# ScalarE's copy ahead of its products, and transposes between the halves of a multiplication, in a deformable convolution

**Profile.** The page is one execution under the profiler, slowest core; times in us unless marked ns, Lnnn a source line. Parts: engine busy times, 40 slices in busy tenths (PEclk is TensorE's granted clock), DMA queues, the critical chain, the costliest instruction groups (busy, mean ns, idle before and its releaser), DMA issues.

```text
span 3927.4 us, 63754 instructions
## 1 busy us (share of the span) xinstructions
PE 3551.4 (90%) x14742; PEld 2228.5 (57%) x14742; DVE 3189.0 (81%) x8651; ACT 2249.3 (57%) x4286; POOL 2739.7 (70%) x2600
## 2 busy tenths in 40 slices
PE   8789999999999989999999999998999888888888
PEld 5456555655555555555555555555555555555555
DVE  3388888878888888888887888888878888888887
ACT  4356555555555556555555555555655555555555
POOL 0077777777777777777777777777777777777775
PEclk9899999999999999999999999999999999999999
DMA  6599999999999999999999999999999999999997
GB/s 206 182 398 410 411 400 410 394 392 409 388 403 399 383 410 395 387 411 396 398 396 389 409 392 396 405 381 410 398 388 410 409 406 404 389 387 410 390 410 310
DMA packets 457326, 1518.82 MB, mean 387 GB/s; under 512 B 49433, under 2 KB 75033, under 8 KB 456729
## 3 DMA queue, kind: packets, MB, share of 16 engines
q0 software_dynamic: 373248, 1359.12, 87.4%
q1 hardware_dynamic: 83764, 156.98, 11.3%
HBM read 1399.51 MB, written 115.62 MB: 386 GB/s over the span
## 4 chain that ended last, share of the span: by engine, by line
DMA 51%; issue 26%; POOL 8%; DVE 8%; PE 5%; ACT 1%; POOLq 1%; DVEq 0%; ACTq 0%; SPq 0%
DMA corners<-corner_table,idx_cur 50%; POOL corners L356 8%; DVE val L578 5%; DVE corners L569 2%; PE acc L731 2%; PE zo L687 1%; PE acc L687 1%; POOLq L354 1%; DMA corner_table<-trow 0%; PE vt L720 0%; ACT trow L372 0%; PE xt L687 0%; DVE trow L517 0%; ACT val L403 0%; PE xt L701 0%
## 5 line engine op out<-in xcount | busy, mean ns | idle before, releaser
L356 POOL DMA_INDIRECT corners<-corner_table,idx_cur x2592 | 2737.8, 1056 | 1156.1 <-issue 894.8
L731 PE MATMUL acc<-val_c,w_cko 128*128 128x384 f32 x6912 | 2438.6, 498 | 2.4 <-ACT val_c L410 2.4
L569 DVE SCALAR_TENSOR_TENSOR corners<-corners,wts_cur 128x512 f32<-128x512 f32 x2592 | 1933.9, 746 | 570.9 <-DMA corners<-corner_table,idx_cur 360.5
L403 ACT ACTIVATE val<-corners,wts_cur 128x256 f32<-128x256 f32 x2592 | 1264.1, 508 | 949.0 <-DVE corners L569 873.8
L731 PEld LDWEIGHTS acc<-val_c,w_cko 128*128 128x128 f32 x6912 | 1286.4, 196 | 738.0 <-issue 65.3
L578 DVE SCALAR_TENSOR_TENSOR val<-corners,wts_cur,val 128x256 f32<-128x256 f32 x2592 | 1237.9, 478 | 38.7 <-ACT val L403 38.5
L720 PE MATMUL vt<-ident,val 128*128 128x128 f32 x5184 | 836.6, 282 | 342.6 <-DVE val L578 338.2
L720 PEld LDWEIGHTS vt<-ident,val 128*128 128x128 f32 x5184 | 606.5, 142 | 697.7 <-DVE val L578 481.6
L410 ACT COPY val_c<-vt 128x768 f32<-128x768 f32 x864 | 689.8, 798 | 444.2 <-PE vt L720 442.3
L687 PE MATMUL zo<-xbuf,woff_c 128*96 128x384 f32 x576 | 218.4, 500 | 0.0
L584 DVE MEMSET breath<- 128x16 f32 x2592 | 186.6, 72 | 0.0
(11 more groups left out here) (66 smaller groups left out, 712.0 us busy)
## 6 DMA issues: line engine op xcount, KB each, us to landing
corner_table<-trow SPq DMA_DIRECT2D x48, 1536.0 KB, 15.4
corners<-corner_table,idx_cur POOLq DMA_INDIRECT x2592, 17.1
out<-out_sb SPq DMA_DIRECT2D x96, 384.0 KB, 11.0
xbuf<-in_x SPq DMA_DIRECT2D x80, 384.0 KB, 6.9
xbuf<-in_x SPq DMA_DIRECT2D x4, 864.0 KB, 10.4
xbuf<-in_x SPq DMA_DIRECT2D x4, 672.0 KB, 8.6
corners<-in_L_conv_w SPq DMA_DIRECT2D x2, 1152.0 KB, 7.5
corner_table<-zeros SPq DMA_DIRECT2D x8, 192.0 KB, 5.9
```

What stands on the lines that cost most here:

```text
L356: nc.gpsimd.indirect_dma_start(out=corners[:, slot, j, :], out_offset=None, in_=tables[m], in_offset=bass.IndirectOffsetOnAxis(ap=idx_cur[ ...
L403: nc.scalar.activation(val[s % 2][:, j, :], corners[:, slot, j, 0:C], ACT.Copy, scale=wts_cur[par][:, col:col + 1]).then_inc(product, 1)
L569: nc.vector.scalar_tensor_tensor(rows[:, :, 0, :], rows[:, :, 1, :], wts_cur[par][:, col:col + 1], rows[:, :, 0, :], ALU.mult, ALU.add).th ...
L731: mm = nc.tensor.matmul(acc[oh][:, 0:GPIX], w_cko[:, half * TAPS + tap, oh * P:(oh + 1) * P], val_c[s % 2][:, half, :], start=(tap == 0 an ...
```

**Starting point.**

- time, median of 3 runs: 3929.32 us (3927.54 to 3930.4)
- the profiled execution's own time: 3929.21 us
- its span: 3927.4 us
- PE busy, share of the span: 3551.4 us, 90%
- VectorE (DVE) busy: 3189.0 us, 81%
- GpSimd (POOL) busy: 2739.7 us, 70%
- ScalarE (ACT) busy: 2249.3 us, 57%
- chain that ended last: DMA 51%, issue 26%, POOL 8%, DVE 8%, PE 5%, ACT 1%
- DVE idle before `lerp` (L569), until a gather landed: 360.5 us
- DVE idle before `mix` (L578), until ScalarE's product: 38.5 us
- ACT idle before `evict` (L410), until the transposes: 442.3 us

**Reference program.**

```python
om = _conv3x3(x, w_off) + b_off            # 27 channels: 9 x-offsets, 9 y-offsets, 9 masks
mask = sigmoid(om[:, 18:27])
sy = off_y + ky + gy; sx = off_x + kx + gx
val = vmap(_bilinear_sample)(x, sy, sx)    # four corners, two weights
val = val * mask[:, None]
out = einsum('nckhw,ock->nohw', val, w.reshape(256, 256, 9))
out = relu(out * inv + (beta - mean * inv))
```

**Patch.** On ScalarE, `evict` of step s (and `finish_group` before it) now stands ahead of `first_product` of step s+1, where it stood behind it; at a block's end the same order is kept. On PE, `multiply` of step s is done in two parts, first output half, then second; the transposes of step s+1 stand between them, where they stood ahead of both. At the last tap of a group both parts still stand ahead of the transposes.

```diff
             def step_b(b, par, s, with_a, left, last=False, last_a=False):
+                if s == TAPS:
+                    finish_group(b, 0)
+                evict(b, s)
                 if s + 1 < TRIPLES:
                     first_product(b, par, s + 1)
                 elif not last:
                     first_product(b + 1, 1 - par, 0)
-                if s == TAPS:
-                    finish_group(b, 0)
-                evict(b, s)
...
                 for s in range(1, TRIPLES):
                     step_b(b, par, s, with_a, left, last, last_a)
+                finish_group(b, 1)
                 if not last:
+                    evict(b + 1, 0)
                     first_product(b + 1, 1 - par, 1)
-                    finish_group(b, 1)
-                    evict(b + 1, 0)
-                else:
-                    finish_group(b, 1)
...
-            def multiply(b, s):
+            def multiply(b, s, sides):
                 tap, h = s % TAPS, s // TAPS
-                pe.wait_ge(evicted, b * TRIPLES + s + 3)
-                if tap == 0:
-                    pe.wait_ge(acc_free, b * GROUPS + (h + 1))
-                for oh in range(HALVES):
+                if sides[0] == 0:
+                    pe.wait_ge(evicted, b * TRIPLES + s + 3)
+                    if tap == 0:
+                        pe.wait_ge(acc_free, b * GROUPS + (h + 1))
+                for oh in sides:
...
-                mm.then_inc(multiplied, 1)
+                if sides[-1] == HALVES - 1:
+                    mm.then_inc(multiplied, 1)
...
-                    if group_end:
-                        multiply(b, s)
+                    multiply(b, s, (0, 1) if group_end else (0,))
                     if s + 1 < TRIPLES:
                         transpose_values(b, s + 1)
                     elif not last:
                         transpose_values(b + 1, 0)
                     if not group_end:
-                        multiply(b, s)
+                        multiply(b, s, (1,))
```

**Effect.** The kernel now needs 7.0% more time.

The changed kernel took 4204.41 us (median of 4 runs, 4203.54 to 4207.47), against 3929.2 us before (median of 4): a ratio of 1.0702, with a 95% interval of 1.0689 to 1.0715. It is 275 us slower. The profiled execution spans 4202.2 us.

What follows compares the result with a forecast made beforehand. VectorE's own work was taken to bound the steps, at 3.84 us each, with the new loop adding 0.98. 219 us outside, 864 x 4.82 = 4165, about 60 and about 85 gave some 4530, put at 4500 us, range 4400 to 4600.

Steps and rivals of the forecast that it cites:

- The loop's length: From a step's last mix over transposes, copy and product to the next step's first mix: about 2.25 us, where it was 1.28.
- VectorE alone, when nothing holds it, brings one mix 1.28 us after the other: VectorE's own pace in the steps, taken as its work without waits: 1.28 us a mix, 3.84 us a step.
- 3.84 + 0.98 = 4.82: Step time in us: VectorE's own 3.84 for three mixes plus 0.98 lost to the loop, over 864 steps 4165 us.
- 4530 forecast: Sum in us of 219 outside the steps, 4165 in them, about 60 for coordinate work and about 85 for group ends.
- group ends and offset work: Products and scaled copies ahead of the copy, 0.9 us 96 times, 85 us; VectorE's coordinate work outside the gap, about 60 us.
- the 219 used: Time outside the steps, taken to stay as it was: 219 us.
- The 4500 us put forward: Whole kernel time after a little was taken off the sum for overlaps of group ends with waits; range 4400 to 4600 us.
- It takes nothing off the loop: PE's split multiplication only lets transposes start earlier; the last pair still waits for the last mix, so it saves nothing.
- Waits for gathers: VectorE's waits for gathers should vanish into the new gap, as gathers get more time.
- The forecast's rival for a time of about 3900 us: Gathers set the pace, the gap falls into existing waits, earlier copies shorten PE's waits: about 3900 us; chance of faster 3%.

**Why the prediction was right in direction and too high in size.**

The prediction said slower, with 4500 us and a range of 4400 to 4600; measured were 4204.41 us, 275 more than before instead of 571.

The main cause of the slowdown is the new order on ScalarE: the copy of a step's transposes stands ahead of the next step's first product, and so VectorE's next mix (its addition to that product) waits for its own last mix, by way of transposes, copy and product. VectorE's wait for that product rose from 38.5 to 907.6 us. With one of three products put back ahead of the copy, and all else as changed, the kernel took 3929.1 us (3926.66 to 3931.24), the time before.

Point by point:

- The loop's length was right: forecast about 2.25 us from the last mix of a step to the first of the next; the trace shows 2.24.
- "VectorE alone, when nothing holds it, brings one mix 1.28 us after the other" is the step that failed. In the changed kernel, with gathers waiting in the ring, mixes follow each other every 1.07 us, and in the kernel before with half the bytes of its gathers there are mixes 1.07 us apart as well. The 1.28 us were a pace set from outside, by the landing of gathers: from 3206 to 3212 us the DMA engines were full and moved 412 GB/s, a gather of 0.524 MB takes 1.28 us at 410 GB/s, and in the last 12 blocks the median lerp started 0.02 us after its gather had landed, where it starts 13.0 us after it in the changed kernel. VectorE showed no idle time there because gaps of 0.1 us at each lerp are not listed as waits. The trace before the change already had mixes 1.07 us apart, at 3342.49, 3343.56 and 3344.63 us, with gathers landed. So VectorE had hidden slack of about 0.2 us a tile. Once the loop stalled it, gathers ran ahead, and it made up two tiles' share of that in every step: a step of 4.39 us, where 3.84 + 0.98 = 4.82 was forecast, 864 x 0.43 = 372 us less.
- The other terms: 4530 forecast, less 372, plus 60 for group ends and offset work (205 us, against 145 forecast), less 15 outside the steps (204 us, against the 219 used), is 4203. The 205 us are what is left of the steps' 3997.8 us without 864 x 4.39, so the sum closes by construction. An estimate from the blocks of 18 steps comes near: 81.1 us without offset work and 84.2 with it, against 18 x 4.39 = 79.0, give some 100 us for group ends and 110 for offset work, where 85 and 60 were forecast. The 219 us were a slip: before the change the span outside the steps is 3927.4 - 3718.4 = 209 us. The 4500 us put forward were 30 below the forecast sum.
- "It takes nothing off the loop", of the split on PE, held for plain steps and missed the ends of the groups. With ScalarE's new order alone the kernel took 4412.85 us: the split saves 208 us there. It takes half a multiplication (1.29 us) out of the way of the transposes at a group's end, and it fills a wait behind which the granted clock otherwise fell to 0.54, with a multiplication of 4.99 instead of 2.75 us. How much of the 208 us each of the two is worth was not separated. On the kernel before, the split alone gave 3927.7 us, nothing that can be measured; there transfers made 48% of the chain that ended last, and PE 7%.
- Waits for gathers did vanish into the new gap, as forecast: from 360.5 to 11.3 us.
- The forecast's rival for a time of about 3900 us, that gathers set the pace, was right about the pace before. It failed on the size: a plain step of the loop takes 4.39 us, more than three gathers of 1.28 us (3.84), so the loop does not fit into those waits.

That the transfers set the pace before is read from the trace and not shown by an experiment: GpSimd's issue is only some 3% behind them (1.24 us for a gather at its shortest, against 1.28). Halving the bytes cut the landing from 15.3 to 3.7 us between 3400 and 3800 us and did not shorten the kernel (3977.87 us in one run), because each gather then took GpSimd 1.11 + 0.30 us, and 54 gathers at that pace make the 75.9 us that a block took. No run lightened GpSimd's work alone.

**What to carry to other kernels.**

Before an in-order engine's work is moved, follow what its next consumer needs first: a copy placed ahead of a product closes a loop through three engines, and one small product ahead of it opens the loop again. When a loop is added to a pipeline, its cost is the new loop less the time in which the engine was paced by others; take an engine's own pace from a place where its inputs lie ready, not from a stretch where it merely shows no idle time, and look whether transfers or another engine come at the same spacing. An order that does nothing by itself (PE's split) can be worth 208 us once another change has put its engine on the path.

**What the runs showed that I had not expected.**

- A gather of half the bytes, which landed in 3.7 us, took GpSimd no less: its instruction lasted 1.11 us on average from 3400 to 3800 us, against 1.01 with all bytes. In the timelines shown or read above, gather instructions last 0.94 to 1.45 us. In the last 12 blocks of the changed kernel, all 145 that last over 1.40 us start just after VectorE has gone from a mix straight into a lerp, and none of the 227 of at most 0.96 us does; in the kernel before it is 14 of 16 and none of 270. The Trainium skill ("GPSIMD Engine Reference", "Specifications") says that GpSimd's interfaces to SBUF are shared with VectorE, with contention for VectorE instructions that have two inputs in SBUF, as lerp and mix have. The rows go with that; no run here took it apart.
- Idle time of PE of 2.37 us, with only small transposes behind it, was followed by a granted clock of 0.54 for some 7 us; with 1.51 us and half a multiplication behind it, the clock stayed at 1.00.
